# The first loads of a gated convolution and expert kernel: two queues, a semaphore each, and where the skip factors are added

**Profile.** The page is one execution under the profiler, slowest core; times in us unless marked ns, Lnnn a source line. Parts: engine busy times, 40 slices in busy tenths (PEclk is TensorE's granted clock), DMA queues, the critical chain, the costliest instruction groups (busy, mean ns, idle before and its releaser), DMA issues.

```text
span 553.8 us, 8649 instructions
## 1 busy us (share of the span) xinstructions
PE 442.0 (80%) x2114; PEld 334.2 (60%) x2114; DVE 313.9 (57%) x1169; ACT 200.3 (36%) x506; POOL 295.5 (53%) x240
## 2 busy tenths in 40 slices
PE   0280799899889718954999999999999999999900
PEld 0170677677768516732777777777777777777700
DVE  3699998987987824622444444444444444444307
ACT  1150543553544213101344444444444444444400
POOL 2700007886885760673466566565656656665630
PEclk9995879969969956987999999999999999999965
DMA  6999202222222399886566666666666666666569
GB/s 260 360 315 393 112 1 96 95 99 93 95 96 85 125 329 325 238 272 200 84 114 110 115 115 115 113 111 113 113 121 105 120 112 113 114 111 111 75 138 359
DMA packets 59349, 85.38 MB, mean 154 GB/s; under 512 B 6460, under 2 KB 47644, under 8 KB 59164
## 3 DMA queue, kind: packets, MB, share of 16 engines
q1 hardware_dynamic: 34726, 45.54, 27.5%
q0 software_dynamic: 20160, 28.37, 26.8%
q10 hardware_dynamic: 4406, 10.81, 6.3%
HBM read 44.91 MB, written 39.80 MB: 153 GB/s over the span
## 4 chain that ended last, share of the span: by engine, by line
PE 67%; DMA 16%; DVE 9%; SPq 3%; ACT 2%; issue 1%; POOL 1%; POOLq 0%; ACTq 0%; DVEq 0%
PE bank L1181 23%; PE bank L1200 17%; DMA wd<-w_down 9%; PE bank L1048 6%; PE bank L1170 4%; PE bank L1191 4%; PE bank L1019 4%; PE bank L1069 4%; DMA payload<-expert_lists 3%; DVE arena L636 2%; PE bank L1090 2%; DMA shd_sb<-sh_down 2%; PE bank L1020 2%; SPq L277 2%; DMA arena<-token_sums 1%
## 5 line engine op out<-in xcount | busy, mean ns | idle before, releaser
L402 POOL DMA_INDIRECT expert_lists<-payload,slots x96 | 113.8, 1185 | 114.8 <-DVE slots L743 85.3
L1181 PE MATMUL bank<-wgu,work 128*128 x432 | 149.2, 469 | 0.2 <-DVE work L954 0.2
L1200 PE MATMUL bank<-wd,work 88*128 x432 | 111.0, 379 | 0.0
L972 DVE TENSOR_TENSOR work<-work,bank 128x176 f32<-128x176 f32 x108 | 36.4, 337 | 122.4 <-ACT work L538 122.4
L1181 PEld LDWEIGHTS bank<-wgu,work 128*128 128x128 f32 x432 | 75.1, 194 | 24.3 <-issue 2.1
L538 ACT ACTIVATE work<-bank 128x176 f32<-128x176 f32 x108 | 34.3, 317 | 120.1 <-PE bank L1181 120.1
L1200 PEld LDWEIGHTS bank<-wd,work 88*128 88x128 f32 x432 | 73.3, 190 | 6.1 <-issue 0.2
L954 DVE COPY work<-bank 128x256 f32<-128x256 f32 x108 | 45.8, 424 | 36.7 <-PE bank L1170 36.0
L417 POOL DMA_INDIRECT token_sums<-shgu_sb,dest x28 | 43.6, 1558 | 25.8 <-DMA token_sums<-shgu_sb,dest 8.9
L417 POOL DMA_INDIRECT token_sums<-q_sb,dest x28 | 43.6, 1558 | 25.1 <-DVE work L966 6.9
L1170 PE MATMUL bank<-ident,payload 128*128 128x128 f32 x216 | 42.4, 279 | 11.4 <-DMA payload<-expert_lists 7.7
(11 more groups left out here) (171 smaller groups left out, 576.3 us busy)
## 6 DMA issues: line engine op xcount, KB each, us to landing
payload<-expert_lists SPq DMA_DIRECT2D x108, 144.5 KB
wgu<-w_gu ACTq DMA_DIRECT2D x1, 6688.0 KB
expert_lists<-blank SPq DMA_DIRECT2D x1, 4768.5 KB, 24.3
wgu<-w_gu SPq DMA_DIRECT2D x1, 4576.0 KB, 18.3
arena<-token_sums SPq DMA_DIRECT2D x8, 512.0 KB, 7.1
wd<-w_down ACTq DMA_DIRECT2D x1, 2992.0 KB
token_sums<-blank SPq DMA_DIRECT2D x1, 2304.0 KB, 27.3
arena<-toeplitz SPq DMA_DIRECT2D x1, 2048.0 KB, 11.6
```

The lines of the kernel that those rows point to most:

```text
L402: nc.gpsimd.indirect_dma_start(lists, bass.IndirectOffsetOnAxis(ap=slots[:, g % 2, b, k:k + 1], axis=0), pay[g % 2][:, b, :], None).then_i ...
L972: nc.vector.tensor_tensor(win(work, H_AT + t % 2 * M, [[1, M]]), win(work, SG_AT + t % 2 * M, [[1, M]]), bank[2 + t % 2][:, M:2 * M], ALU. ...
L1181: last = nc.tensor.matmul(bank[2 + t % 2][:, 0:2 * M], xT_half(t, k), wgu[:, bass.ds(e * WGU_E + k * 2 * M, 2 * M)], start=(k == 0), stop= ...
L1200: last = nc.tensor.matmul(bank[6 + t % 2][:, 0:L], hT_half(t, c), wd[:, bass.ds(e * WD_E + c * L, L)], start=(c == 0), stop=(c == 1))
```

**Timings so far.**

| what | value |
|---|---|
| median of three runs | 557.69 us (557.36 to 562.7) |
| the profiled execution | 555.63 us, its span 553.8 us |
| busy share of the span | PE 80%, DVE 57%, GpSimd (POOL) 53%, ACT 36% |
| first TensorE matmul starts | 24.84 us |
| SyncE's issue of the second context load | 8.57 us long, from 4.15 us |
| landing of the last blank store of the lists | 14.6 us after its issue at 35.25 us |

**Task.**

```python
# attention-like part: k = v = ctx, q = layernorm(x)
kv  = einsum('bhil,bhjl->bijhl', k, v)
y   = causal_convolution(kv, ssm_kernel[h])       # by FFT, length L
out = einsum('bijhl,bhil->bjhl', y + kv * D[h], q)
x   = x + tanh(g_xattn) * out
# mixture of experts: 32 experts, the top 6 of 4 of 8 groups, and a shared expert
x   = x + tanh(g_ffn) * (routed(layernorm(x)) + shared(layernorm(x)))
```

**Modification.** SyncE's queue keeps the first rows, half of the Toeplitz array, the other rows and the rest; ScalarE's queue issues the skip factors, the first context, the other half of the array and the gates. Each has a semaphore of its own. ScalarE writes sixteen scaled identities; VectorE adds eight of them at once to the array, after each half of the first products. GpSimd no longer takes part, and the tanh of the gates follows the first group.

```diff
-            sp.dma_start(rows[:, 0:GB, :], x_v[:, 0:GB, :]).then_inc(first_in, 16)
-            sp.dma_start(win(arena, CTX_AT, [[1, CG]]), ctx_t[0]).then_inc(first_in, 16)
-            sp.dma_start(gates[:, 0:1], g_xattn.partition_broadcast(P)).then_inc(first_in, 16)
-            sp.dma_start(gates[:, 1:2], g_ffn.partition_broadcast(P)).then_inc(first_in, 16)
-            sp.dma_start(skip_sb[:, :], skip_d.partition_broadcast(P)).then_inc(toe_in, 16)
-            sp.dma_start(toe_v, toeplitz).then_inc(toe_in, 16)
-            sp.dma_start(rows[:, GB:B, :], x_v[:, GB:B, :]).then_inc(rest_in, 16)
+            sp.dma_start(rows[:, 0:GB, :], x_v[:, 0:GB, :]).then_inc(rows_in, 16)
+            load_toe(sp, 0)
+            sp.dma_start(rows[:, GB:B, :], x_v[:, GB:B, :]).then_inc(others_in, 16)
...
+        def load_toe(eng, s):
+            eng.dma_start(win(arena, TOE_AT + s * HALF * L, [[1, HALF * L]]),
+                          toeplitz[:, s * HALF * L:(s + 1) * HALF * L]).then_inc(toe_in[s], 16)
...
# GpSimd
-            pool.wait_ge(toe_in, 32)
-            for h in range(HALF, NH):
-                skip = win(work, h * P, [[1, P]])
-                ins = nc.gpsimd.tensor_scalar(skip, ident[:, :], skip_sb[:, h:h + 1], None, ALU.mult)
-            link(ins)
-            for h in range(HALF, NH):
-                diag = win(arena, TOE_AT + h * L, [[1, P]])
-                last = nc.gpsimd.tensor_tensor(diag, win(work, h * P, [[1, P]]), diag, ALU.add)
-            last.then_inc(toe_done, 1)
...
# ScalarE
+            act.dma_start(skip_sb[:, :], skip_d.partition_broadcast(P)).then_inc(skip_in, 16)
+            act.dma_start(win(arena, CTX_AT, [[1, BLK * HD * GB]]), ctx_t[0]).then_inc(ctx_in, 16)
+            load_toe(act, 1)
+            act.dma_start(gates[:, 0:1], g_xattn.partition_broadcast(P)).then_inc(gates_in, 16)
+            act.dma_start(gates[:, 1:2], g_ffn.partition_broadcast(P)).then_inc(gates_in, 16)
             act.wait_ge(iota_done, 6)
-            act.wait_ge(first_in, FIRST_IN)
-            nc.scalar.activation(gates[:, :], gates[:, :], ACT.Tanh).then_inc(tanh_done, 1)
+            act.wait_ge(skip_in, 16)
+            for h in range(NH):
+                last = nc.scalar.activation(win(work, h * P, [[1, P]]), ident[:, :], ACT.Identity,
+                                            scale=skip_sb[:, h:h + 1])
+                if h % HALF == HALF - 1:
+                    last.then_inc(skip_done, 1)
...
# VectorE, in products(), after each half s of the first group
+                        if not route:
+                            diag = win(arena, TOE_AT + s * HALF * L, [[L, HALF], [1, P]])
+                            dve.wait_ge(toe_in[s], 16)
+                            dve.wait_ge(skip_done, s + 1)
+                            nc.vector.tensor_tensor(diag, win(work, s * HALF * P, [[P, HALF], [1, P]]), diag,
+                                                    ALU.add).then_inc(toe_done, 1)
...
# VectorE, in group(), first group
-                    dve.wait_ge(toe_in, 32)
-                    for h in range(HALF):
-                        diag = win(arena, TOE_AT + h * L, [[1, P]])
-                        last = nc.vector.scalar_tensor_tensor(diag, ident[:, :], skip_sb[:, h:h + 1], diag, ALU.mult, ALU.add)
-                    last.then_inc(toe_done, 1)
-
-                    dve.wait_ge(rest_in, REST_IN)
+                    dve.wait_ge(others_in, 16)
                     dve.wait_ge(norm_x_done, 1)
                     layernorms(GB, B - GB, norm_x[:, :, GB:B], norm_others_done)
...
# VectorE, start
-            dve.wait_ge(first_in, FIRST_IN)
+            dve.wait_ge(rows_in, 16)
```

More of the change, by code:

```diff
@@ L153, in win @@
             return bass.AP(t, at, [[int(np.prod(t.shape[1:])), parts]] + [list(d) for d in dims])
-        toe_v = win(arena, TOE_AT, [[L, NH], [1, L]])
         pay = [payload[:, :, :], payload_2[:, :, :]]
@@ L160, in build @@
         newton = win(arena, NEWTON_AT, [[B, 3], [1, B]])
-        first_in, toe_in, rest_in = sem("first_in"), sem("toe_in"), sem("rest_in")
+        rows_in, ctx_in, gates_in, others_in, rest_in = (
+            sem("first_rows_in"), sem("first_context_in"), sem("gates_in"), sem("other_rows_in"), sem("rest_in"))
+        toe_in = [sem(f"toeplitz{s}_in") for s in range(2)]
+        skip_in, skip_done = sem("skip_in"), sem("skip_done")
         consts_done = sem("consts_done")
@@ L259, in load_down @@
                           w_down[a:b].rearrange("e p n -> p e n")).then_inc(done, 16)
-        FIRST_IN, REST_IN = 16 * 4, 16 * 7
+        GATES_IN, REST_IN = 16 * 2, 16 * 6
+        def load_toe(eng, s):
+            eng.dma_start(win(arena, TOE_AT + s * HALF * L, [[1, HALF * L]]),
+                          toeplitz[:, s * HALF * L:(s + 1) * HALF * L]).then_inc(toe_in[s], 16)
         V_FIRST, V_LOOP = 32, 35
@@ L525, in _ @@
             group(-1, True, False)
+            act.wait_ge(gates_in, GATES_IN)
+            nc.scalar.activation(gates[:, :], gates[:, :], ACT.Tanh).then_inc(tanh_done, 1)
             for g in range(NG - 1):
@@ L747, in group @@
                     layernorms(0, GB, norm_x[:, :, 0:GB], norm_x_done)
+                    dve.wait_ge(ctx_in, 16)
                 if attend:
@@ L774, in group @@
                     if not route:
+                        dve.wait_ge(toe_done, 2)
                         sum_rest(0)
@@ L940, in _ @@
             dve.wait_ge(tanh_done, 1)
+            dve.wait_ge(rest_in, REST_IN)
             for g in range(NG - 1):
@@ L1012, in convolve @@
                     pe.wait_ge(products_ready, (g + 1) * 2 + s + 1)
+                    if not route:
+                        pe.wait_ge(toe_done, s + 1)
                     for hh in heads:
@@ L1154, in _ @@
             pe.wait_ge(iota_done, 6)
-            pe.wait_ge(toe_done, 2)
             group(-1, True, False)
```

**Estimate beforehand.** VectorE was taken to bound the first 55 us; its normalization of the other rows was to end at 27.1 us, 7.6 before 34.76, shifting everything behind. 557.7 less 7.6 gave 550.1 us, predicted as 550, range 546.5 to 554.

**Effect.** The edit saved 1.6% of the run time.

The changed kernel takes 551.21 us (median of four runs, 549.16 to 552.88) against 558.57 us (median of four, 557.36 to 562.7): a ratio of 0.9844 with a 95% interval of 0.98 to 0.9887, so it is 1.1 to 2% faster. The profiled execution took 551.89 us, its span 549.9 us.

The account below looks back on a forecast made before the run.

Parts of the forecast that it names:

- Removes both waits: VectorE's early stage: neither its start at 8.31 us behind four loads nor its idling until 26.89 us for seven rest loads remains.
- The new wait for the Toeplitz array: VectorE, after half of the products at 12.5 us: waits for the first half of the array, put at 13.5 us.
- The other rows: Loads within the first 4.5 MB: at 352 GB/s they land by about 17 us; normalizing them ends at 27.1 us.
- the way to no gain: Queues mix the transfers, other rows land with the rest near 27 us, time stays near 557 us; 0.24 for within 1%.
- The sum: Early VectorE steps together: normalizing the other rows ends at 27.1 us, 7.6 us before 34.76; 557.7 less 7.6 is 550.1 us.
- well ahead: TensorE starts convolving near 15 us instead of 25, well ahead of VectorE's end of normalizing at 27.1 us.
- where it idles: ScalarE, early stage: its sixteen small scalings and one more table load fall into its idle time.
- Behind this everything shifts: After the early stage: a chain of work that shifts with it, the wait for the expert weights too, keeping the 7.6 us.

**Why the prediction was right, and which of its steps were not.**

The forecast was 550 us, within 546.5 to 554, from a first product with q 7.6 us earlier; the kernel went from 558.57 to 551.21 us (ratio 0.9844, 0.98 to 0.9887).

**The main cause.** In the kernel before, two waits held the first product with q at the same point. VectorE normalized the rows of the other groups only when all seven loads behind one shared semaphore had landed, at 26.9 us, and was ready at 34.76 us. TensorE started only behind GpSimd's work on the diagonals, at 24.84 us, and ScalarE's copy of the eighth head, which that product needs, ended at 34.24 us. The timeline of the kernel before has the three:

```profile
24.84 1.94 PE L1039 MATMUL bank<-ident,arena 128*128 128x128 f32 x8 [24.84 <-POOL arena L388]
...
26.92 4.02 DVE L599 BATCH_NORM_STATS2 arena<-rows 128x6 f32<-128x256 f32 x12 [5.42 <-DMA shd_sb<-sh_down]
...
33.84 0.40 ACT L450 COPY arena<-bank 128x288 f32<-128x288 f32 x1 [0.36 <-PE bank L1020]
```

The change takes away both: the statistics of the other rows start at 20.74 us, TensorE at 14.76, the eighth copy ends at 25.36, and the product starts at 28.41 us. Three profiles of the kernel before have the product at 35.13 us in the mean, so 6.72 us are gained, and 6.55 of them are still there when the sums are loaded near the end. Each half alone was run. With a semaphore of its own for the other rows as the only change, VectorE normalized 5.1 us earlier and then stood idle for 4.32 us until 34.03 us, and the time did not move (ratio 1.0002, 0.9964 to 1.004). With everything but that semaphore, TensorE started at 14.8 us but the product came at 33.75 us, and the ratio was 0.9946 (0.9916 to 0.9975).

**"Removes both waits": wrong for the first of them.** The forecast had VectorE start near 5 us, once it no longer waited for the gates; it took the landing of the first rows to stay what it was beside a second queue, and gave no reason. VectorE started at 8.20 us, against 8.31. The rows, which had landed 3.5 us after their issue, now took 7.4. With all loads put back in one queue, the rows and skip factors first, the rows took 3.5 us again, VectorE started at 4.39 us, the product came at 25.41 us, and the kernel took 549.34 us. This step was the gravest miss. Why the rows came late is open. It did not begin with the big loads of the second queue: by 5 us that queue had moved 0.01 MB, all of it in small packets, and the first queue 0.42 MB where it had moved 1.04 before. The Trainium skill's page "DMA: Bandwidth & Descriptors" says under "Issuing engines are not separate DMA queues" that transfers started by different engines run on the same 16 DMA engines and interleave, and that a second issuer saves only issue time. The trace agrees that the second queue made the first rows land no sooner: 7.4 us beside it, 3.5 without.

**The new wait for the Toeplitz array: not there.** VectorE was to reach the end of its first half of the products at 12.5 us and to wait until 13.5 us for the first half of the array. That half was issued at 1.25 us and landed 10.6 us later, at 11.9. VectorE's first add began at 15.44 us right behind the products, 1.22 us long as forecast (1.24).

**The other rows: later than forecast, and it did not matter.** They were put at 17 us and landed at 19.1 (issued at 1.79, 17.3 us); they did not wait for the rest, as the way to no gain that the forecast named would have had it. VectorE was not free until 20.74 us, where 19.3 was forecast. The normalization took 7.67 us against 7.87.

**The sum: 1.3 us off, and that by luck.** The steps put the product at 28.41 us instead of 27.1, a gain of 6.35 us against 34.76 and not 7.6. The mis-sized term is VectorE's start, 3.2 us too late. A wait of 1.0 us that did not come, products and adds that took 8.3 us where 9.1 were forecast, and the 0.2 us of the normalization made up for most of it.

**TensorE "well ahead": right, but under-read.** The forecast took TensorE's earlier start as a side condition. It is the other half of the cause: the eighth copy of the kernel before ended 0.5 us ahead of the product (0.8 and 1.3 us in two more profiles), so no more than that was to be had from the semaphore alone. In the changed kernel it ends 3.05 us ahead of the product.

**ScalarE's scalings "where it idles": not quite, and at no cost.** They ran from 8.85 to 13.63 us and put off its first normalization, ready for it at 12.5 us, to 13.54 us. TensorE's start moved with that, inside the 3.05 us of slack.

**"Behind this everything shifts": right.** Against the first profile of the kernel before, the lead fell from 6.35 us at the first product to 4.84 at the wait for the expert weights, which looked like a gain given back. Two more profiles of the kernel before showed that the first of them had run quickly: one stretch of 189 matmuls took 43.29 us there and 44.77 in the second, at mean granted TensorE clocks of 0.92 and 0.89, and 44.37 us in the changed kernel, at 0.88. Against the mean of three the lead is 6.72, 6.63 and 6.55 us at the product, the weights and the sums. The medians, 7.4 us apart, and the ratio's interval (6.3 to 11.2 us of 558.57) leave room for a little more than that; no trace shows where it would be. So that the medians came so close to the 7.6 us of the forecast is in part chance.

**What to carry to other kernels.**

Before a wait is removed, look for the wait that ended second at the same instruction: here it ended 0.5 us earlier, so a semaphore of its own for the other rows brought nothing that could be measured alone, and the rest of the change 3.0 us (1.4 to 4.7), where both together brought 7.4. A semaphore shared by loads of different urgency makes the first wait for the last. A second queue did not make the first load land sooner here; with the urgent load first in one queue and the big ones behind it, it landed 3.9 us sooner. Where two profiles disagree along their course with the medians, take the profile of the kernel before a second time before looking for a loss.

**What the runs showed of the hardware.**

- With a second queue, headed by 8 KB of skip factors, a 512 KB load at the head of the first took 7.4 us instead of 3.5, and less was moved in all: 0.43 MB by 5 us instead of 1.04. A 512 KB context behind the skip factors in the second queue took 10.7 us, behind them in the only queue 6.3, and ahead of them 4.3. The skip factors took 6.7 us at the head of the second queue; behind the first rows in the only queue they landed in time for ScalarE to start at 6.50 us instead of 7.56.
- Around small loads the DMA engines moved little. In the kernel before, two gates of 0.5 KB and the skip factors stand in the queue ahead of the 2 MB Toeplitz array, which was issued at 3.20 us; from 5 to 7 us the DMA share was 0.07, at 4 GB/s. With all loads in one queue and the skip factors right behind the first rows, 25 GB/s were moved from 4.0 to 5.5 us. That the small loads are the cause is read from their place in the queue and was not tried by a run.
- Scaling a 128x128 tile by a column took ScalarE 0.30 us (4.78 us for sixteen) and GpSimd 0.81 us (6.48 for eight).
- Executions of one and the same kernel spread over 7.5 us (556.29 to 563.8 in nineteen). Two profiles of it lay 2.5 us apart by 197 us, 1.5 us of that in a stretch where the mean granted TensorE clock was 0.89 instead of 0.92.
- A step of the chain can name the wrong releaser. In the changed kernel the chain goes from the first product with q back to a copy of ScalarE that ended as the product began; but that is the twelfth copy by the timeline, and the product waits for the eighth, which had ended at 25.36 us. VectorE's own normalization set the start:

```profile
28.00 0.41 ACT arena L451
...
28.41 0.68 DVE arena L645
```
```profile
24.96 0.40 ACT L451 COPY arena<-bank 128x288 f32<-128x288 f32 x1 [0.33 <-PE bank L1028]
...
28.32 0.17 DVE L616 SCALAR_TENSOR_TENSOR norm_x<-arena,norm_x 128x12 f32<-128x12 f32 x1
28.41 0.68 DVE L645 TENSOR_TENSOR arena<-arena,q_sb 128x512 f32<-128x512 f32 x1
```
